# A graph layer's clears and row fetches: the last clear behind the last store, and five tiles a layer fetched row by row by ScalarE

**Profile.** How to read it: one execution, slowest core, us unless ns; L and a number is a source line. 1 busy time by engine, 2 the same in 40 slices (tenths; PEclk the granted TensorE clock), 3 DMA queues, 4 the chain that set the end, 5 groups by cost and what they waited for, 6 DMA issues and landing times.

```text
span 803.6 us, 21993 instructions
## 1 busy us (share of the span) xinstructions
PE 723.2 (90%) x5829; PEld 699.2 (87%) x5829; DVE 669.4 (83%) x1023; ACT 572.3 (71%) x1731; POOL 593.5 (74%) x631
## 2 busy tenths in 40 slices
PE   0489999999999989999978899899889989989997
PEld 0489899989999979999868899889889989889886
DVE  7878888988998879889368888889889888879982
ACT  7787777777877758778377677667767767758661
POOL 7777777777777777777647777777777777777774
PEclk9999999999999999999989999999999999999999
DMA  7422232232232232232222222222222222222221
GB/s 239 127 54 60 61 115 59 62 112 59 63 112 62 60 110 60 62 111 60 57 88 55 58 59 60 59 63 62 59 62 60 59 60 62 59 59 60 63 60 46
DMA packets 41292, 58.67 MB, mean 73 GB/s; under 512 B 13788, under 2 KB 27088, under 8 KB 41168
## 3 DMA queue, kind: packets, MB, share of 16 engines
q0 software_dynamic: 19968, 40.93, 19.5%
q1 hardware_dynamic: 19008, 15.60, 6.2%
q10 hardware_dynamic: 2192, 0.73, 0.4%
HBM read 46.08 MB, written 4.84 MB: 63 GB/s over the span
## 4 chain that ended last, share of the span: by engine, by line
POOL 42%; PE 22%; issue 18%; DVE 7%; SPq 5%; DMA 4%; ACT 1%; DVEq 0%; POOLq 0%
POOL gathered L414 42%; PE gather_ps L1040 9%; PE window_ps L995 6%; SPq L304 4%; DVE source_onehot L764 3%; DMA gathered<-rows,src_sb 3%; PE edge_ps L1040 2%; PE block_ps L1095 2%; SPq L307 1%; ACT h_rows L478 1%; PE block_ps L1075 1%; PE block_ps L1107 1%; DMA rows<-h_rows 1%; PE block_ps L1073 1%; DVE gathered L775 1%
## 5 line engine op out<-in xcount | busy, mean ns | idle before, releaser
L414 POOL DMA_INDIRECT gathered<-rows,src_sb x608 | 574.9, 946 | 196.2 <-issue 180.9
L764 DVE TENSOR_TENSOR source_onehot<-other_block_ps,constants_sb 128x1664 fp32r<-128x1664 f32 (+1 forms) x276 | 497.9, 1818 | 19.9 <-PE edge_ps L1040 13.7
L533 ACT ACTIVATE select<-constants_sb,key 128x96 f32<-128x96 f32 x766 | 224.9, 364 | 152.3 <-PE window_ps L995 132.5
L541 ACT ACTIVATE select<-select,weight,minus_weight 128x96 f32<-128x96 f32 x766 | 298.0, 457 | 30.9 <-issue 5.4
L1040 PE MATMUL gather_ps<-parts,source_onehot 128*128 128x256 f32 x2300 | 311.7, 290 | 1.1 <-DVE source_onehot L764 1.1
L1040 PEld LDWEIGHTS gather_ps<-parts,source_onehot 128*128 128x128 f32 x2300 | 286.4, 193 | 2.2 <-DVE source_onehot L764 2.2
L995 PE MATMUL window_ps<-select,gathered 128*128 128x96 f32 x1492 | 201.0, 277 | 37.1 <-DMA gathered<-rows,src_sb 30.3
L995 PEld LDWEIGHTS window_ps<-select,gathered 128*128 128x128 f32 x1492 | 185.0, 194 | 47.5 <-issue 27.4
L1040 PE MATMUL edge_ps<-parts,source_onehot 128*128 128x256 f32 x1150 | 158.0, 292 | 6.5 <-DVE parts L783 5.1
L740 DVE TENSOR_TENSOR sums<-sums,window_ps 128x96 f32 x392 | 98.4, 251 | 77.2 <-PE window_ps L995 52.0
L1040 PEld LDWEIGHTS edge_ps<-parts,source_onehot 128*128 128x128 f32 x1150 | 145.4, 195 | 11.3 <-DVE parts L783 5.6
(11 more groups left out here) (92 smaller groups left out, 216.5 us busy)
## 6 DMA issues: line engine op xcount, KB each, us to landing
rowwise_rows<-rows SPq DMA_DIRECT2D x1536, 0.5 KB
act_rows<-rows ACTq DMA_DIRECT2D x1024, 0.5 KB
gathered<-rows,src_sb POOLq DMA_INDIRECT x608, 2.6
sums<-zeros SPq DMA_DIRECT2D x6, 1024.0 KB
x_sb<-x_blocks SPq DMA_DIRECT2D x5, 320.0 KB, 5.7
rows<-h_rows SPq DMA_DIRECT2D x5, 320.0 KB, 2.7
rows<-h_rows SPq DMA_DIRECT2D x24, 64.0 KB
out_rows<-h_rows SPq DMA_DIRECT2D x24, 64.0 KB
```

The source lines that it names most:

```text
L414: nc.gpsimd.indirect_dma_start(out=gathered[:, s, k, :], out_offset=None, in_=rows[l], in_offset=bass.IndirectOffsetOnAxis(ap=src_sb[:, t: ...
L533: last = nc.scalar.activation(select[:, s, k, :], numbers[:, 0:COLS], ACT.Abs, bias=key[:, ds(g * GROUP + k, 1)], scale=-1.0)
L541: last = nc.scalar.activation(select[:, s, k, :], select[:, s, k, :], ACT.Relu, bias=weight[:, ds(g * GROUP + k, 1)], scale=minus_weight[: ...
L764: nc.vector.tensor_tensor(source_onehot[:, blocks, :], sources_ps[:, None, k * P:(k + 1) * P].to_broadcast([P, count, P]), node_id[:, bloc ...
```

**Starting point.**

| what | value |
|---|---|
| median of three runs | 806.15 us (805.7 to 806.48) |
| the profiled execution's own time | 805.43 us |
| its span | 803.6 us |
| GpSimd busy | 593.5 us (74%) |
| TensorE busy | 723.2 us (90%) |
| VectorE busy | 669.4 us (83%) |
| ScalarE busy | 572.3 us (71%) |

**Task.**

```python
h = jnp.maximum(_layernorm(x, axis=-1), 0.0)
# _L0_gnn_ref: ew = (edge_weight - min) / (max - min + 1e-08)
# _rgcn_conv:
xj = x[src]
for r in range(4):
    m = m + (edge_type == r)[:, None] * (xj @ W[r])
m = m * ew[:, None]
out = segment_sum(m, dst, num_segments=N) + x @ root + bias
# h = relu(conv(h, W1, root1, b1)); h = conv(h, W2, root2, b2)
return x + h
```

**Change tried.** The sixth clear of the first layer is issued after the last store, and after a wait for all stores, not before the last store. ScalarE issues one fetch behind every Abs too (before: behind the third and fourth of four), so 8 a group and 32 a lap, and fetches five tiles a layer, for laps 7, 11, 15, 19 and 23. `load_starts` (not in the diff) loads 16 row starts whenever fewer than `ACT_ROWS_PER_GROUP` are left.

```diff
--- before.py
+++ after.py
@@ -58,9 +58,9 @@
 ROWWISE_LAPS = ((4, 8, 12, 16, 20, 24), (4, 8, 12, 16, 20, 24))
 ROWWISE_PER_LAP = (32, 32)
 CLEARED_BLOCKS = 4
-ACT_ROW_LAPS = (8, 13, 18, 24)
+ACT_ROW_LAPS = (7, 11, 15, 19, 23)
 ACT_ROWS_FROM = 2
-ACT_ROWS_PER_GROUP = 6
+ACT_ROWS_PER_GROUP = 2 * GROUP
 ROW_BYTES = F * 4
 INDEX_RUN = 16
 FIRST_SPLITS = {1: (0,), 2: (1,), 3: (2,), 4: (3,), 5: (4,)}
@@ -361,16 +361,19 @@
                         values = row_starts(mybir.EngineType.SP, rowwise_index, i, p, run)
                     fetch_row(sp, l, values.pop(0), rowwise_rows, rowwise_buffer(l, i), p, rowwise_gathered[l][i])
 
+            def clear_sums(fin, b):
+
+                first = b + 1 - CLEARED_BLOCKS
+                sp.dma_start(sums_of[:, :, first * P:(b + 1) * P],
+                             zeros[:, None, 0:CLEARED_BLOCKS * P].to_broadcast([P, R, CLEARED_BLOCKS * P])
+                             ).then_inc(fin["sums_released"], 16)
+
             def store_block(l, fin, b):
                 made, goes = (h_rows[1], rows[1]) if l == 0 else (out_sb, out_rows)
                 sp.wait_ge(fin["staged"], b + 1)
                 sp.dma_start(goes[ds(b * P, P), :], made[:, ds(b * F, F)]).then_inc(fin["stored"], 16)
-                if fin is regular_finish[0] and (b + 1) % CLEARED_BLOCKS == 0:
-
-                    first = b + 1 - CLEARED_BLOCKS
-                    sp.dma_start(sums_of[:, :, first * P:(b + 1) * P],
-                                 zeros[:, None, 0:CLEARED_BLOCKS * P].to_broadcast([P, R, CLEARED_BLOCKS * P])
-                                 ).then_inc(fin["sums_released"], 16)
+                if fin is regular_finish[0] and (b + 1) % CLEARED_BLOCKS == 0 and b + 1 < LAST:
+                    clear_sums(fin, b)
 
             def store(l, fin):
                 made, goes = (h_rows[1], rows[1]) if l == 0 else (out_sb, out_rows)
@@ -384,6 +387,10 @@
                         store_block(l, fin, b)
                 sp.wait_ge(fin["staged"], BLOCKS)
                 sp.dma_start(goes[LAST * P:N_NODES, :], made[0:LAST_NODES, LAST * F:]).then_inc(fin["stored"], 16)
+                if fin is regular_finish[0]:
+
+                    sp.wait_ge(fin["stored"], 16 * BLOCKS)
+                    clear_sums(fin, LAST - 1)
                 flag = flag_value(sp) if fin is regular_finish[l] else None
                 sp.wait_ge(fin["stored"], 16 * BLOCKS)
                 return flag
@@ -532,7 +539,7 @@
                 for k in tiles:
                     last = nc.scalar.activation(select[:, s, k, :], numbers[:, 0:COLS], ACT.Abs,
                                                 bias=key[:, ds(g * GROUP + k, 1)], scale=-1.0)
-                    fetch_rows(l, g // SLOTS, k >= 2)
+                    fetch_rows(l, g // SLOTS, 1)
                 last.then_inc(key_distanced[l], 1)
 
                 act.wait_ge(key_distanced[l], g + 1 - raw_groups(l))
```

**Predicted.** The prediction took GpSimd's stream of row gathers to bound the kernel. It summed 0.9 us (first layer's tile), 2.8 us (earlier store) and 1.25 us (second layer's tile) to 4.9 us off 806.15, so 801.2 us, range 799.3 to 804.0.

**Outcome.** About level: a run takes 0.25% more time than it did.

The changed kernel takes 808.13 us (median of 16 runs, 806.87 to 810.58), the kernel before 806.33 us in as many runs: a ratio of 1.0025, with a 95% interval of 1.0018 to 1.0031. It is slower by a quarter of a per cent. The profiled execution is the longest of the 16, 810.58 us with a span of 808.8 us, so its stages are to be read for where the time went, and its sums are up to 2.5 us over the median's.

A forecast was written before the change was run, and what follows sets the result against it.

The forecast's parts named there:

- The turn of the layers: Between the layers: the last store, no longer behind the 1 MB clear, lands about 2.8 us earlier; clear stays off path.
- The fifth tile: GpSimd's gathers: one tile fewer a layer saves 1.25 us in the second layer, about 0.9 us in the first.
- ScalarE's time to spare: First layer: ScalarE waits 12.2 us for TensorE in 100 us, 1.9 us a lap, enough to hold the added work.
- What the fetches cost: On ScalarE: eight more fetches, each stretching an Abs about 0.07 us, and half a load, about 1.2 us a lap.
- The way to the other side: First layer: fetches exceed ScalarE's 1.9 us, TensorE then GpSimd wait, 0.5 us a lap, 811 us; chance of slower 0.06.

**Why the prediction was wrong.**

**The main cause.** In the first layer the change makes ScalarE's own program the longest of the four engines' laps. ScalarE fetches 32 rows a lap instead of 24, and for them loads 16 row starts twice a lap instead of one and a half times. Over eighteen laps a lap went from 15.55 to 16.07 us, the first layer's last store moved from 404.02 to 412.55 us in the profiled runs, and TensorE, whose product with the root weights had not waited at all before (0.0 us), waited 13.2 us for ScalarE's copy of `block_cols`, and GpSimd, which may not overwrite a slot before TensorE has used it, has 9.2 us of idle time before 404 us that ends in a wait for TensorE, in place of 3.7 us:

```profile
POOL gathered L414 <- PE window_ps L995: 3.7, 12, 0.3
```

```profile
POOL gathered L421 <- PE window_ps L1002: 9.2, 14, 2.0
```

The changed kernel took 808.13 us. With these fetches put back in the first layer alone the kernel took 801.83 us, and with one in four of the loads left out, every fetch kept and a quarter of the fetched rows being other ones, it took 799.42 us; the kernel before took 806.33, 805.66 and 805.91 us beside the three. TensorE waited for no fetched row in the changed kernel (0.0 us before the matmuls that read `act_rows`). Denser fetches and added loads together pass the limit, the denser fetches alone do not; the added loads alone were not measured, so whether they would do it without the fetches stays open. The forecast was 801.2 us, in a range of 799.3 to 804.0 us.

**The turn of the layers: right.** The forecast was that the last store, no longer behind a 1 MB clear, lands 2.8 us sooner, and that the late clear stays off the path. With the clear moved alone the kernel took 802.85 us against 805.66, 2.8 us less, and GpSimd's first gather came 2.64 us after the store's issue in place of 5.54. The Trainium skill says in "DMA: Bandwidth & Descriptors", section "Queues, rings and completion order", that each DMA engine takes the descriptors of a ring in order. By that rule a small store is taken up only behind the descriptors of the transfer issued before it on the same queue; the 5.54 and 2.64 us of the two traces agree.

**The fifth tile: right, and too small for the first layer.** It was put at 1.25 us in the second layer and 0.9 us in the first. Where ScalarE kept up (one in four loads left out) the first layer's last store came at 402.12 us, against 404.04 with the clear alone, 1.9 us earlier, and the second layer was 393.05 us long against 394.22, 1.2 us shorter. In the changed kernel itself the second layer gained 0.4 us.

**ScalarE's time to spare: the step that failed.** The prediction took 12.2 us of waits for TensorE in 100 us, 1.9 us a lap, as free time. But a row of the waits gives an idle stretch whole to the engine whose semaphore came last, and ScalarE's own queue was loading row starts in many of them. This is one such wait in the kernel before, its timeline and the load of the same moment:

```profile
151.49 0.45 ACT L541 ACTIVATE select<-select,weight,minus_weight 128x96 f32<-128x96 f32 x1
...
151.91 1.03 PE L995 MATMUL window_ps<-select,gathered 128*128 128x96 f32 x8
...
153.27 0.38 ACT L533 ACTIVATE select<-constants_sb,key 128x96 f32<-128x96 f32 x1 [1.32 <-PE window_ps L995]
```

```profile
L307 ACTq TENSOR_LOAD <-act_row_index x1: 1416/1416/1416, 151.8 to 151.8; - x1
```

The Relu before it ends at 151.94, the load runs from 151.8 for 1.42 us, TensorE's window ends at 152.94, and the Abs starts at 153.27. The wait is listed as 1.32 us for TensorE, and ScalarE could not have started sooner if TensorE had been done long before. Seven of the 14 waits, 7.3 of the 12.2 us, have a load inside them. 4.9 us are left, and 3.1 us of waits for `block_ps` that the prediction did not count: 8.0 us in 100, or 1.2 us a lap. A sign of it was on the row itself: its longest wait, 1.3 us, is as long as a load.

**What the fetches cost: too low.** It was put at 1.2 us a lap: eight more fetches, each stretching an Abs by 0.07 us, and half a load. These are the first Abs and the last Relu of a group without a load, in the kernel before and in the changed one:

```profile
191.77 0.38 ACT L533 ACTIVATE select<-constants_sb,key 128x96 f32<-128x96 f32 x1 [1.06 <-PE window_ps L995]
...
194.16 0.45 ACT L541 ACTIVATE select<-select,weight,minus_weight 128x96 f32<-128x96 f32 x1
```

```profile
192.80 0.38 ACT L540 ACTIVATE select<-constants_sb,key 128x96 f32<-128x96 f32 x1 [0.16 <-issue]
...
195.46 0.45 ACT L548 ACTIVATE select<-select,weight,minus_weight 128x96 f32<-128x96 f32 x1
```

The group takes 2.84 us before (191.77 to 194.61) and 3.11 us after (192.80 to 195.91), which is 4 x 0.27 = 1.1 us a lap of four groups, twice the 0.07 us for each added fetch; half a load more is 0.65 us; and the fetch that follows a load, now behind the first Abs, holds up the second one by 0.21 us, twice a lap. By these rows it is about 2.2 us. The spare time was set 0.7 us too high and the cost 1.0 us too low; the balance, forecast as 0.7 us to the good, was 1.0 us short by these rows. The laps grew by 0.74 us between 100 and 220 us, and by 0.52 us over the eighteen laps, so the rows give the sign and the order of the loss, not its exact size. The changed kernel behind a load, which ends just before the first Abs here:

```profile
188.21 0.19 ACT L513 CAST source_cols<-src_sb 128x3 f32<-128x3 int32 x1
189.29 0.38 ACT L540 ACTIVATE select<-constants_sb,key 128x96 f32<-128x96 f32 x1 [0.89 <-issue]
189.36 0.47 ACTq L304 DMA_DIRECT2D act_rows<-rows  x1
189.88 0.38 ACT L540 ACTIVATE select<-constants_sb,key 128x96 f32<-128x96 f32 x1 [0.22 <-issue]
189.96 0.23 ACTq L304 DMA_DIRECT2D act_rows<-rows  x1
```

**The chance.** The way to the other side was described in the prediction nearly as it came about: selects late, TensorE and then GpSimd waiting, 0.5 us a lap over 20 laps, 10 us lost against 4.9 won. It came with 0.52 us a lap over eighteen laps. The last store came 8.5 us later than before, and 10.4 us later than where ScalarE kept up with the same fetches (402.12 us). It was given 6 in 100, although the estimate left only 0.7 of 15 us a lap between the two outcomes, and neither of its two terms was known that well.

**What to carry to other kernels.**

An engine's idle time is spare time only after what its own queue did meanwhile has been taken off: register loads and DMA issues are not counted as busy, and a wait that is as long as a load is most likely the load. Before work is put on an engine that is off the path, add up its whole program for one lap, issue and loads included, and compare that with the lap; the last few tenths of a microsecond decide between nothing and a loss in each lap. A store that another engine waits for should be issued before a bulk transfer on the same queue, and this was worth 2.8 us with one issue moved.

**What the runs showed of the hardware.**

- A load of 16 row starts into ScalarE's registers takes 1.29 us (median of 80), 81 ns a value. The Trainium skill says in "Runtime: NRT & Kernel Launch", section "Instruction fetch mechanics", of TENSOR_LOAD, there the runtime's own register loads, that it takes about 200 ns a register even in bulk. By that page's figure 16 values would be 3.2 us, an estimate. The trace differs: 1.29 us, from an index table that lies in the core's own SBUF, and the measurement decides.
- The first fetch issued after such a load takes 0.47 us on ScalarE's queue, the ones after it 0.23 us.
- A kernel written with ten more loads a layer whose values nothing reads had the same 64 loads on ScalarE in its trace: such an experiment has to use what it loads.
- The two kernels in which ScalarE was the bound scattered from run to run by 3.7 and 5.5 us (806.87 to 810.58, 809.69 to 815.19); the cause stays open.
